# First message layer of a graph network: one-hot matmul sums in place of a running scan

### What is the reference?

```python
msg_in = concat([x[src], x[dst]], -1)
h = relu(msg_in @ Wm1 + bm1)          # 256 wide
h = relu(h @ Wm2 + bm2)               # 256 wide
messages = h @ Wm3 + bm3              # 128 wide
agg = segment_sum(messages, dst) / clip(count, 1)
z = layernorm(x + x + relu(concat([x, agg]) @ Wn1 + bn1) @ Wn2 + bn2)
...
msgs = z[dst] @ Wd + z[src] @ Ws + edge_weight * ww + bm
agg = where(count > 0, segment_max(msgs, dst), 0)
out = layernorm(z + relu(z @ W1a + agg @ W1b + b1) @ W2 + b2)
...
```

### What was edited?

The 128-wide pieces of the hidden activations become the stationary side of the second linear step, so its result has edges on the partitions and 256 features along the row. VectorE adds the bias, ScalarE applies the ReLU and VectorE makes the low part. ScalarE builds a one-hot matrix of each edge's destination modulo 128, and TensorE sums the messages of a tile by node with it, a column of ones giving the count. VectorE adds the result, masked, to two neighbouring node blocks of a table in SBUF, which the node stage reads. The scan, the counting and the old path stay as a fallback that a value of the input chooses; it does not run here. Part of the preparation for the second layer moves into the start of this stage.

```diff
+W2 = H + 2
...
-                def layer2_short(t, s):
-
-                    q = s % 2
-                    pe.wait_ge(s_lo, 2 * t + 2)
-                    for m in range(2):
-                        at_least(pe, s_h2, 2 * t - 2 + m + 1)
-                        pairs = [(w, r, k) for w, r in ((wm2_hi, h1_hi), (wm2_lo, h1_hi), (wm2_hi, h1_lo)) for k in range(2)]
-                        for n, (w, r, k) in enumerate(pairs):
-                            last = pe.matmul(hid[m][:, :], w[:, k, P * m:P * m + P], r[:, q, k, :],
-                                             start=(n == 0), stop=(n == len(pairs) - 1))
...
+                def layer2_short(t, s):
+
+                    q = s % 2
+                    pe.wait_ge(s_lo, 2 * t + 2)
+                    for c in range(2):
+                        at_least(pe, s_biased, 2 * t - 2 + c + 1)
+                        for jj in range(2):
+                            j = 2 * c + jj
+                            out, here = u_ps[c][:, H * jj:H * jj + H], slice(P * j, P * j + P)
+                            for k in range(2):
+                                pe.matmul(out, h1_hi[:, q, k, here], wm2_hi[:, k, :], start=(jj == 0 and k == 0), stop=False)
+                                pe.matmul(out, h1_hi[:, q, k, here], wm2_lo[:, k, :], start=False, stop=False)
+                                last = pe.matmul(out, h1_lo[:, q, k, here], wm2_hi[:, k, :], start=False,
+                                                 stop=(jj == 1 and k == 1))
+                        last.then_inc(s_u, 1)
+
+                def segment_sum(t, s):
+                    q = s % 2
+                    pe.wait_ge(s_mlo, t + 1)
+                    pe.wait_ge(s_pick, t + 1)
+                    at_least(pe, s_add, 2 * t - 2)
+                    for j in range(G):
+                        pe.matmul(seg_ps[q][:, 0:W2], pick0[:, q, j, :], m_hi[:, q, j, :], start=(j == 0), stop=False)
+                        last = pe.matmul(seg_ps[q][:, 0:H], pick0[:, q, j, :], m_lo[:, q, j, :], start=False, stop=(j == G - 1))
+                    last.then_inc(s_seg, 1)
...
+                def relu2_short(t, s, c):
+                    q = s % 2
+                    act.wait_ge(s_biased, 2 * t + c + 1)
+                    at_least(act, s_seg, t - 1)
+                    act.activation(m_hi[:, q, 2 * c:2 * c + 2, 0:H], biased[:, c, :].rearrange("p (j f) -> p j f", f=H),
+                                   ACT.Relu).then_inc(s_mhi, 1)
+
+                def distance(t, s):
+
+                    at_least(act, s_pick, t)
+                    for j in range(G):
+                        act.activation(apart[:, j, :], lane[:, :], ACT.Abs, bias=col(slot, t * G + j)).then_inc(s_apart, 1)
+
+                def choose(t, s):
+                    act.wait_ge(s_apart, t * G + G)
+                    at_least(act, s_seg, t - 1)
+                    act.activation(pick0[:, s % 2, :, :], apart[:, :, :], ACT.Relu, bias=one[:, :], scale=-1.0).then_inc(s_pick, 1)
...
+                            distance(t, s)
+                            if not ends(i, s, 1):
+                                relu1_short(t + 1, (s + 1) % U)
+                            choose(t, s)
+                            for c in range(2):
+                                relu2_short(t, s, c)
...
+                def add_bias(t):
+
+                    at_least(dve, s_mlo, t)
+                    for c in range(2):
+                        dve.wait_ge(s_u, 2 * t + c + 1)
+                        dve.tensor_tensor(biased[:, c, :], u_ps[c][:, :], bias[:, :], ALU.add).then_inc(s_biased, 1)
+
+                def message_low(t, s):
+                    q = s % 2
+                    dve.wait_ge(s_mhi, 2 * t + 2)
+                    dve.scalar_tensor_tensor(m_lo[:, q, :, :], biased[:, :, :].rearrange("p c (j f) -> p (c j) f", f=H), 0.0,
+                                             m_hi[:, q, :, 0:H].bitcast(F32), ALU.max, ALU.subtract).then_inc(s_mlo, 1)
+
+                def add(t, s):
+
+                    b = dve.value_load(block_i[0:1, t:t + 1] if isinstance(t, int) else block_i[0:1, bass.ds(t, 1)],
+                                       min_val=0, max_val=NB - 1)
+                    dve.wait_ge(s_seg, t + 1)
+                    at_least(dve, s_add, 2 * t)
+                    for part, mask in enumerate((in_low, in_next)):
+                        here = agg[:, bass.ds(b * W2 + part * W2, W2)]
+                        dve.scalar_tensor_tensor(here, seg_ps[s % 2][:, 0:W2], col(mask, t), here,
+                                                 ALU.mult, ALU.add).then_inc(s_add, 1)
...
+                            if not ends(i, s, 1):
+                                low_part(t + 1, (s + 1) % U)
+                            if isinstance(t, int) and t == 1:
+                                segment_ranks()
+                            if not ends(i, s, 2):
+                                selection(i + (s + 2) // U, t + 2, (s + 2) % U)
+                            add_bias(t)
+                            if not (isinstance(t, int) and t < 2):
+                                add(t - 2, (s - 2) % U)
+                            message_low(t, s)
...
-                        pool.indirect_dma_start(hg[:, u, :], None, sum_t, bass.IndirectOffsetOnAxis(
-                            ap=idx[:, u:u + 1], axis=0)).then_inc(s_g[u], 16)
...
-                            last = pe.transpose(bank[0][:, P * h:P * h + P], hg[:, u, P * h:P * h + P], ident)
+                            f0 = W2 * k + P * h
+                            last = pe.transpose(bank[0][:, P * h:P * h + P], agg[:, f0:f0 + P], ident)
```

More of the change, by code:

```diff
@@ new lines, in program @@
+            s_biased, s_apart, s_pick, s_seg, s_add, s_const, s_bias_ps, s_bias = (
+                sem("l0_" + x) for x in "biased apart pick seg add const bias_ps bias".split())
+            s_lanes, s_first, s_ends, s_ended, s_turned, s_rank, s_split, s_w3, s_ww3 = (
+                sem("p_" + x) for x in "lanes first ends ended turned rank split w3 ww3".split())
+            s_keep = [sem(f"l0_keep{s}") for s in range(U)]
+            s_st = [sem(f"l0_store{s}") for s in range(2)]
+            s_h1, s_w2, s_h2, s_scan, s_out_ps, s_out, s_zero = (
+                sem("l0_" + x) for x in "h1 w2 h2 scan out_ps out zero".split())
@@ L480, in program @@
+            s_coarse, s_row_idx, s_row, s_rowf, s_fine, s_cnt, s_deg_ps, s_deg, s_end, s_hg = (
+                sem("c_" + x) for x in "coarse row_idx row rowf fine cnt deg_ps deg end hg".split())
             assert IT + 1 == NB
-            s_h1 = s_lo
             def ends(i, s, ahead):
@@ L503, in fetch_row, with short, body, long @@
                         ap=row_idx[:, :], axis=0)).then_inc(s_row, 16)
-                def gathers(both):
+                def short():
+                    pool.iota(lane_i[:, :], pattern=[[1, P]], base=0, channel_multiplier=0).then_inc(s_lanes, 1)
+                    pool.iota(nth_i[:, :], pattern=[[1, WIN]], base=1, channel_multiplier=0).then_inc(s_lanes, 1)
+                    def body(i):
+                        for s in range(U):
+                            t = i * U + s
+                            pool.wait_ge(s_idx, t + 1)
+                            at_least(pool, s_pre, 2 * t - 2 * U + 2)
+                            pool.sem_inc(s_turn, 1)
+                            for j in range(G):
+                                pool.indirect_dma_start(ga[:, s, j, :], None, a_t, bass.IndirectOffsetOnAxis(
+                                    ap=ia[:, s, j:j + 1], axis=0)).then_inc(s_g[s], 16)
+                    over(pool, body, IT)
+                def long():
                     def body(i):
@@ new lines, in long, with body @@
+                def long():
+                    for s in range(U):
+                        sp.dma_start(keep[:, s, :], keep_t[T * s:T * s + T].partition_broadcast(P)).then_inc(s_keep[s], 16)
+                    def body(i):
+                        for s in range(U):
+                            t = i * U + s
+                            if not ends(i, s, U):
+                                kr = keep_t[bass.ds((t + U) * T, T)].partition_broadcast(P)
+                                sp.wait_ge(s_scan, 2 * t + 2)
+                                sp.dma_start(keep[:, s, :], kr).then_inc(s_keep[s], 16)
+                            out = sum_t[bass.ds(t * T, T), :].rearrange("(j p) f -> p j f", p=P)
+                            sp.wait_ge(s_out, 2 * t + 2)
+                            sp.dma_start(out, rowed[:, s % 2, :, :]).then_inc(s_st[s % 2], 16)
+                    over(sp, body, IT)
+                    for q in range(2):
+                        sp.wait_ge(s_st[q], TILES // 2 * 16)
@@ L564, in _ @@
+                either(sp, short, long)
             @block.tensor
@@ L627, in transpose_out @@
                         last.then_inc(s_out_ps, 1)
-                def tiles(pre_of, layer2):
```

(144 more changed lines are left out.)

405 lines of the change are left out of this document (193 added, 212 removed).

### What did one profiled run look like?

The page is one execution under the profiler, slowest core; times in us unless marked ns, Lnnn a source line. Parts: engine busy times, 40 slices in busy tenths (PEclk is TensorE's granted clock), DMA queues, the critical chain, the costliest instruction groups (busy, mean ns, idle before and its releaser), DMA issues. The chain is left out here.

```text
span 2497.5 us, 47048 instructions
## 1 busy us (share of the span) xinstructions
PE 2133.3 (85%) x11064; PEld 1810.4 (72%) x11064; DVE 1572.0 (63%) x3403; ACT 967.3 (39%) x2024; POOL 1689.8 (68%) x1714
## 2 busy tenths in 40 slices
PE   7488888888888888888887977998998989899888
PEld 5366777777776776776766976786787877788777
DVE  5577887777787777777775654454444544444544
ACT  4355555555555555555555751111111111111111
POOL 3277777677777777777662337777777777777774
PEclk8799999999999999999998986556556565555655
DMA  9778888778788888878784433333333333333332
GB/s 310 240 227 237 243 243 238 232 230 234 232 236 240 233 233 241 244 225 242 212 225 122 130 101 80 83 84 81 84 83 82 84 81 82 83 81 84 82 82 53
DMA packets 338431, 414.81 MB, mean 166 GB/s; under 512 B 50575, under 2 KB 289986, under 8 KB 338376
## 3 DMA queue, kind: packets, MB, share of 16 engines
q1 hardware_dynamic: 269448, 243.19, 32.0%
q0 software_dynamic: 68928, 170.98, 26.3%
HBM read 283.26 MB, written 130.72 MB: 166 GB/s over the span
## 5 line engine op out<-in xcount | busy, mean ns | idle before, releaser
L515 POOL DMA_INDIRECT ga<-a_t,ia x784 | 824.0, 1051 | 337.5 <-issue 211.4
L1111 POOL DMA_INDIRECT gp<-p_t,ia x784 | 747.6, 954 | 260.0 <-issue 212.9
L726 DVE TENSOR_TENSOR_SCAN sc<-keep,sc,h 128x512 f32<-128x512 bf16 x392 | 488.2, 1275 | 108.6 <-ACT h L671 106.6
L1306 ACT COPY rowed<-bank 128x512 f32<-128x512 f32 x196 | 114.9, 586 | 861.6 <-PE bank L1218 861.6
L671 ACT ACTIVATE h<-bank,bm 128x512 f32<-128x512 f32 x392 | 270.0, 689 | 313.5 <-PE bank L613 313.5
L1355 DVE TENSOR_TENSOR_SCAN sc<-pen,sc,bank 128x512 f32<-128x512 bf16 x196 | 250.6, 1279 | 203.0 <-PE bank L1209 202.3
L716 DVE SCALAR_TENSOR_TENSOR h_lo<-bank,h_hi 128x512 fp32r<-128x512 f32 x392 | 262.4, 689 | 162.4 <-ACT h_hi L665 161.4
L592 PE MATMUL bank<-sel,win 128*128 128x512 f32 x392 | 195.0, 497 | 192.1 <-DMA ga<-a_t,ia 191.3
L1227 PEld LDWEIGHTS bank<-pick,rowed 128*128 128x128 f32 x1568 | 342.1, 320 | 0.8 <-DVE pick L1363 0.7
L1227 PE MATMUL bank<-pick,rowed 128*128 128x64 f32 x1568 | 339.4, 395 | 0.3 <-issue 0.3
L665 ACT ACTIVATE h_hi<-bank 128x512 fp32r<-128x512 f32 x392 | 235.2, 600 | 246.4 <-PE bank L570 227.2
(11 more groups left out here) (183 smaller groups left out, 2772.9 us busy)
## 6 DMA issues: line engine op xcount, KB each, us to landing
scan_t<-rowed SPq DMA_DIRECT2D x196, 512.0 KB
keep<-keep_t SPq DMA_DIRECT2D x196, 128.0 KB
rel<-rel_t SPq DMA_DIRECT2D x196, 128.0 KB
win<-bb_t SPq DMA_DIRECT2D x392, 64.0 KB
pen<-pen_t SPq DMA_DIRECT2D x196, 128.0 KB, 3.0
bb_t<-bb_s SPq DMA_DIRECT2D x10, 1280.0 KB, 7.2
ga<-a_t,ia POOLq DMA_INDIRECT x784
gp<-p_t,ia POOLq DMA_INDIRECT x784
```

The source lines that it names most:

```text
L515: pool.indirect_dma_start(ga[:, s, j, :], None, a_t, bass.IndirectOffsetOnAxis(ap=ia[:, s, j:j + 1], axis=0)).then_inc(s_g[s], 16)
L726: dve.tensor_tensor_scan(sc[:, q, h, :], keep[:, s, :], h2[:, q, h, :], sc[:, 1 - q, h, T - 1:T], ALU.mult, ALU.add).then_inc(s_scan, 1)
L1111: pool.indirect_dma_start(gp[:, s, j, :], None, p_t, bass.IndirectOffsetOnAxis(ap=ia[:, s, j:j + 1], axis=0)).then_inc(s_g[s], 16)
```

### How long did it take before?

| | before |
|---|---|
| median of three runs | 2497.67 us (2494.16 to 2504.63) |
| profiled execution: its time, its span | 2499.51 us, 2497.5 us |
| TensorE, VectorE, ScalarE, GpSimd busy, share of the span | 85%, 63%, 39%, 68% |
| in 500 to 1000 us: TensorE, VectorE, ScalarE, GpSimd busy | 428.15, 383.91, 281.64, 362.77 us |
| in 500 to 1000 us: granted clock, DMA share, GB/s | 0.98, 0.81, 236 |
| in 1440 to 1500 us: granted clock, DMA share, GB/s | 0.85, 0.35, 98 |
| in 1624 to 2400 us: granted clock, DMA share, GB/s | 0.57, 0.32, 83 |

### Faster or slower?

Run time went down by 4.0%.

The changed kernel takes 2399.28 us (median; 2395.66 to 2401.32) where the kernel before took 2500.07 us on the same chip: a ratio of 0.9597, 95% interval 0.957 to 0.9623, or 101 us less.

| stretch, us | before | after | difference |
|---|---|---|---|
| start to the first selection matmul | 110.66 | 111.57 | +0.9 |
| first to last tile of the edge stage (195 steps) | 1210.7 (6.21 each) | 1120.5 (5.75 each) | -90.2 |
| last tile to the first transpose of the node stage | 21.3 | 15.4 | -5.9 |
| node stage, to the first gather of the second layer | 144.2 | 142.0 | -2.2 |
| second layer | 1010.6 | 1009.9 | -0.7 |

A forecast was written before the change was run, and what follows sets the result against it. The prediction took three close limits, TensorE, VectorE and a loop through ScalarE, to bound the edge stage at 5.85 us a tile: 196 x 0.36 = 70 us saved, some 7 us more at its end; 2415 us predicted, range 2330 to 2500.

The forecast's parts named there:

- The edge stage goes from 6.21 to 5.85 us a tile and saves 70 us: First layer's edge stage: 196 tiles each fall by 0.36 us, from 6.21 to 5.85 us, saving 70 us.
- The gathers land sooner without the store and the keep load, and TensorE's wait goes: Edge stage, DMA 81% busy: dropping the 512 KB store and 128 KB load removes TensorE's 0.87 us wait a tile.
- The counting goes with its row fetch: Edge stage: counting and its row fetch are removed per tile; GpSimd's roughly 5.3 us a tile was taken to include the fetch.
- GpSimd falls from 5.3 us, row fetch included, to about 5.0 us a tile, as the gathers land sooner: Edge stage, GpSimd: four gathers of 1.056 us, gaps and row fetch, roughly 5.3 us a tile, fall to about 5.0 us.
- TensorE 5.7, VectorE 5.4 and the loop from one bias add through ScalarE to the next 5.6 us are three limits close together; ScalarE takes 4.1 us: Edge stage, per tile: TensorE 5.7, VectorE about 5.4, bias-add loop near 5.6, ScalarE about 4.1 us; 5.85 us taken.
- Slower, if the narrow matmuls take 0.165 us: Edge stage, TensorE: short matmuls do not halve, 6.8 us a tile, kernel ends near 2600 us; slower had chance 0.15.
- About 7 of 10.4 us at the stage's end: Edge stage's end, last copy to first node transpose: with sums in SBUF, some 7 of 10.4 us go.
- Tables and a memset cancel the shorter preparation: Edge stage's start: tables and a wide memset move there and cancel the shorter preparation.

### Why the time fell, and where the prediction held

The main cause: in the kernel before, the edge stage was paced by how early the gathers of source rows could start and how soon they landed, and the change removed what made them late on both sides, the counting passes and the 512 KB store of every tile. With the store left out of the kernel before, it took 2448 us (ratio 0.974); with the counting left out, 2450 us (0.978); with both out and the old scan, transposes and copies all in place, 2346 us (0.937). So the new arithmetic is no faster by itself; what it brings is that the sums and counts no longer need the store and the counting. By the ratios the changed kernel's 2399 us (0.960) are 56 us worse than the old arithmetic without the two, and 44 us came back (2360 us, 0.942) when one VectorE pass read its second operand from PSUM.

How the two lie on one path: VectorE copies the indices for the tile four ahead at the end of a tile's work, behind the scan and, in two of four tiles, behind counting passes. GpSimd waits for the copy, issues four gathers at 1.25 us or more each, the rows land, TensorE and ScalarE work on the tile, and only behind that tile's scan does VectorE get to the next copy. In one tile of the kernel before, a counting pass ran from 813.35 us, the copies followed at 814.64, the gathers went out from 815.81 to 821.24, and TensorE, 3.20 us idle, began at 826.21. Over the stage TensorE waited 0.87 us a tile for rows and GpSimd waited for copies and buffers in the same stretch: neither was the limit, the loop was. With the store out, the landing (the time from the end of a tile's last issue to its first matmul, where TensorE waited) fell from 4.27 to 3.48 us. With the store out and the fetches all but gone, moving the two index copies (0.17 us each) ahead of the counting passes, with every pass kept, took the kernel from 2447 to 2361 us, 91 us by the ratios. On the landing the trace agrees with the Trainium skill, "DMA: Bandwidth & Descriptors", section "Latency and other measured facts", which says that HBM access takes longer under high load: with the DMA share down from 0.82 to 0.47 the changed kernel's landing took 3.14 us. How much of that is the access and how much a wait behind other transfers, no run here separates.

Point by point:

- *The edge stage goes from 6.21 to 5.85 us a tile and saves 70 us.* Right in direction and near in size: 5.75 us and 90 us. The reason given for 5.85, three limits on TensorE, VectorE and a loop through ScalarE, was not the one: the measured pace is GpSimd's (below), so the nearness is in part luck.
- *The gathers land sooner without the store and the keep load, and TensorE's wait goes.* The landing did get shorter, and the step held as a cause, not in full: 0.38 us a tile of the 0.87 stayed. With the store and load put back into the changed kernel alone, 63 of its 101 us were lost (2466 us).
- *The counting goes with its row fetch.* This term was mis-sized. The sum gave the fetch 0.3 us of GpSimd and VectorE's passes no price of their own. Without the fetches alone the kernel before gained 10 us; without all of the counting, 55 us; the passes cost because the index copies stood behind them.
- *GpSimd falls from 5.3 us, row fetch included, to about 5.0 us a tile, as the gathers land sooner.* This step failed. The 5.3 us were already without the fetch: gathers and gaps took 5.25 us (679.8 + 166.2 us over 161 tiles), with the fetch 5.56 (37.9 + 11.6 us more). In the changed kernel gathers and gaps take 5.66 us (712.2 + 203.8 us over 647/4 tiles), GpSimd waits for almost nothing, and so it became the pace. Less DMA traffic did not shorten a gather's time on GpSimd: without the store alone its mean stayed at 1065 ns (1058 before). One gather in four is issued while VectorE makes the new 1024-wide pass from two SBUF operands and then takes longer, 1.77 and 1.52 us in two tiles looked at, in place of 0.95. With that operand in PSUM the mean fell from 1.10 to 0.95 us and the kernel to 2360 us.
- *TensorE 5.7, VectorE 5.4 and the loop from one bias add through ScalarE to the next 5.6 us are three limits close together; ScalarE takes 4.1 us.* The limits were mis-sized: narrow matmuls run at 0.12 us, so 24 of them take 2.90 us, what 12 wide ones took before, and not 3.1, and the first part takes 1.36 us (801.98 to 803.34 us) and not 1.5. Where rows are there in time the kernel with the PSUM operand steps at 5.1 to 5.2 us (the lower quartile of all its steps is 5.22), so neither TensorE nor the loop needs more. VectorE is busy 5.06 us a tile and ScalarE 4.09 (704.13 and 569.18 us of 800, 5.75 us a tile). None of them was the limit.
- *Slower, if the narrow matmuls take 0.165 us.* Did not happen, by the same 0.12 us.
- *About 7 of 10.4 us at the stage's end.* Held, though the 10.4 counts from the start of the last two copies: from the end of the last work on the sums to the first node transpose 9.3 us became 2.1. From the first matmul of the last tile to that transpose the gain is 5.9 us (21.3 to 15.4).
- *Tables and a memset cancel the shorter preparation.* Held: the first selection matmul starts at 111.57 us, 110.66 before.

The total of 2415 us was 16 us above the measured 2399; its terms, 70 and 7 us off 2498, give 2421. That it came so near is in part luck, as errors cancel in it: the counting was worth more and TensorE needed less than the sum had, and GpSimd's gathers got longer where the sum had them freed.

### What carries over to other kernels?

When two engines both wait in the same stretch, look for the loop between them, and for the small instruction in it that stands behind long ones: here a copy of 0.17 us whose place was worth 91 us once the store was gone (moving it with the store in place was not tried). A large change that wins may win by what it happens to take away; leave that out of the old kernel alone before you credit the new arithmetic. And after a wait is gone, ask which queue is now full and which instruction of another engine makes its entries longer.

### What was not expected of the hardware?

A GpSimd gather issued while VectorE runs a pass with two SBUF operands does not get on until the pass ends. In the changed kernel one gather, issued at 802.86 us into a pass from 802.60 to 803.81, ended at 804.63, 0.82 us after it; the next long one ended at 810.22, again 0.82 us after its pass, while a gather alone takes 0.95 us. The Trainium skill, "SBUF — State Buffer", section "Who interferes with whom", states that a VectorE instruction with two SBUF inputs contends with a GpSimd instruction that reads SBUF, and one with at most one, outside the modes that use both ports, does not; the trace agrees, with 1.77 us beside the first kind of pass and 0.95 us beside the second. The effect was there before the change: the scan reads two SBUF operands too, 94 of 518 gathers from 300 to 1100 us took more than 1.1 us, and every one of them ran beside a scan (in the changed kernel 123 of 557, each beside its 1024-wide pass; with that pass's second operand in PSUM one of 579). In the timeline of the kernel before the gather ends 0.75 us after the second of two scans:

```profile
804.26 2.52 DVE L726 TENSOR_TENSOR_SCAN sc<-keep,sc,h 128x512 f32<-128x512 bf16 x2 [0.68 <-ACT h L671]
...
805.60 1.93 POOL L515 DMA_INDIRECT ga<-a_t,ia  x1 [0.31 <-issue]
```

For the same columns in all, narrow matmuls cost no more than wide ones: 24 with 256 columns and a new weight load each took 2.90 us, 12 with 512 columns 2.89 us.

The savings of store and counting were more than additive (157 us together, 64 and 55 alone). That fits a loop in which either delay alone still keeps the rows late; which part of the loop takes up the difference was not measured.

One thing stays open. In the changed kernel the very first gather took 14.48 us, from 87.83 to 102.31, while VectorE cleared the table of sums (11.02 us from 90.31). In the kernel before the first gather took 1.03 us. A memset of 5.39 us at the start of the second layer left gathers beside it at 0.95 us, so the memset alone does not explain it; it was not tried.
